# A cross attention step in another order, on five engines

**Profiler page.** One profiled execution on the slowest core, in us unless ns is written; L12 is line 12 of the kernel. 1 busy time (PEld: TensorE's weight loads), 2 busy tenths in 40 slices (PEclk: granted clock), 3 DMA queues, 4 the chain that ended last, 5 costly groups with the idle time before them and its releaser, 6 DMA issues. The chain is left out here.

```text
span 7396.9 us, 99822 instructions
## 1 busy us (share of the span) xinstructions
PE 5328.9 (72%) x32914; PEld 3644.1 (49%) x32914; DVE 4230.5 (57%) x5019; ACT 3291.1 (44%) x5357; POOL 2695.8 (36%) x1959
## 2 busy tenths in 40 slices
PE   6777899858000067888888788788887887885798
PEld 3443688747000054555455455545554554454576
DVE  7888444435989935555555555555555555554212
ACT  5554444411000025555555555555555555553234
POOL 4444000000005715555545554555455455543000
PEclk8888899979555589999899999999998999897899
DMA  0000000030000020000000000000000000000000
GB/s 15 9 9 7 19 9 11 16 92 0 0 0 2 0 67 23 15 24 11 20 20 24 10 20 20 16 18 19 21 11 24 15 24 10 20 14 18 12 9 14
DMA packets 255911, 127.00 MB, mean 17 GB/s; under 512 B 143609, under 2 KB 248529, under 8 KB 253265
## 3 DMA queue, kind: packets, MB, share of 16 engines
q1 hardware_dynamic: 255569, 122.27, 6.1%
HBM read 71.52 MB, written 50.72 MB: 17 GB/s over the span
## 5 line engine op out<-in xcount | busy, mean ns | idle before, releaser
L2466 POOL TENSOR_TENSOR cross_part<-cross_part,cross_sT 128x512 f32<-128x512 f32 (+2 forms) x1280 | 1351.8, 1058 | 979.6 <-ACT cross_sT L2371 899.3
L2531 DVE TENSOR_TENSOR cross_run<-cross_run,cross_ps_s 128x1024 f32<-128x1024 f32 x512 | 624.2, 1219 | 1155.6 <-ACT cross_sT L2363 1155.6
L2189 PE MATMUL cross_ps_s<-cross_qT,cross_kT 64*128 64x256 f32 x6144 | 908.4, 425 | 353.5 <-DVE cross_run L2531 172.6
L2548 DVE TENSOR_TENSOR cross_sT<-cross_sT,cross_ps_m 128x2048 f32<-128x2048 f32 (+1 forms) x512 | 884.1, 1748 | 34.6 <-PE cross_ps_m L2209 30.4
L2189 PEld LDWEIGHTS cross_ps_s<-cross_qT,cross_kT 64*128 64x128 f32 x6144 | 579.2, 199 | 604.8 <-issue 206.2
L2363 ACT ACTIVATE cross_sT<-cross_ps_s 128x1024 f32<-128x1024 f32 x768 | 788.0, 1026 | 122.5 <-PE cross_ps_s L2189 122.3
L2371 ACT ACTIVATE cross_sT<-cross_sT 128x2048 f32<-128x2048 f32 (+1 forms) x512 | 757.8, 1480 | 96.7 <-DVE cross_sT L2548 96.2
L2225 PE MATMUL cross_ps_u<-cross_sT,cross_v 128*64 128x256 f32 (+1 forms) x6144 | 783.1, 408 | 1.2 <-ACT cross_sT L2371 1.2
L1696 PE MATMUL dout_ps<-dout_w,delta_o 128*128 x512 | 63.6, 289 | 794.0 <-DMA dout_w<-in_delta_out_dram 782.6
L2466 POOL TENSOR_TENSOR cross_part<-cross_sT 128x512 f32<-128x512 f32 x256 | 326.8, 1276 | 805.3 <-ACT cross_sT L2371 792.7
L2225 PEld LDWEIGHTS cross_ps_u<-cross_sT,cross_v 128*64 128x64 f32 (+1 forms) x6144 | 446.6, 147 | 318.3 <-issue 106.2
(11 more groups left out here) (362 smaller groups left out, 9838.2 us busy)
## 6 DMA issues: line engine op xcount, KB each, us to landing
skew_rel_dram<-cross_skew SPq DMA_DIRECT2D x16, 1632.0 KB, 5.3
cross_cs<-in_ctx_dram SPq DMA_DIRECT2D x16, 704.0 KB
cross_skew<-skew_rel_dram SPq DMA_DIRECT2D x16, 616.0 KB, 4.7
skew_prob_dram<-cross_pcat SPq DMA_DIRECT2D x16, 616.0 KB, 5.5
ffn_w<-in_ffn_w_dram SPq DMA_DIRECT2D x32, 256.0 KB, 2.8
experts_w<-in_moe_w_dram SPq DMA_DIRECT2D x16, 256.0 KB, 3.0
dproj_wpad<-in_delta_w_dram SPq DMA_DIRECT2D x1, 3000.0 KB, 10.5
cross_pcat<-skew_prob_dram SPq DMA_DIRECT2D x16, 152.0 KB, 3.8
```

The costliest lines, as they stand in the source:

```text
L2189: mm = nc.tensor.matmul(ps_s[g % 2][:, o, i, :], kT[p % 2][rows, kt * P:(kt + 1) * P], qT[rows, p, :], start=True, stop=True)
L2466: nc.gpsimd.tensor_tensor(dst, left, right, ALU.add).then_inc(parted, 1)
L2531: nc.vector.tensor_tensor(run[:, :, :, :], best_yet, ps_s[g % 2][:, :, :, :], ALU.max).then_inc(peaked, 1)
L2548: nc.vector.tensor_tensor(tiles, tiles, bc(ps_m[:, o, :], 1, hi - lo), ALU.add).then_inc(shifted, 1)
```

**Timings so far.**

| what | before |
|---|---|
| median of 3 runs | 7398.26 us |
| lowest and highest | 7397.85 and 7402.38 us |
| profiled execution | 7398.65 us |
| its span | 7396.9 us |
| TensorE matmul busy | 5328.9 us, 72% |
| VectorE busy | 4230.5 us, 57% |
| ScalarE busy | 3291.1 us, 44% |
| GpSimd busy | 2695.8 us, 36% |
| HBM traffic | 17 GB/s over the span |

**Task.**

```python
def _L1_xattn_ref(x, context, Wq, Wk, Wv, Wk_ip, Wv_ip, Wk_ap, Wv_ap, Wo, bo, rel_k, rel_v, alpha, beta):
    H, D, SCALE, TEXT, IMG, MAXREL = 16, 64, 64 ** -0.5, 77, 16, 16
    ...
    ctx_t = context[:, :TEXT]
    ctx_i = context[:, TEXT:TEXT + IMG]
    ctx_a = context[:, TEXT + IMG:]          # 1601 - 93 = 1508 rows
    ...
    sim = jnp.einsum('bihd,bjhd->bhij', q, k) * SCALE
    dist = jnp.clip(jnp.arange(TEXT)[None, :] - jnp.arange(nq)[:, None], -MAXREL, MAXREL) + MAXREL
    sim = sim + jnp.einsum('bihd,ijd->bhij', q, rel_k[dist]) * SCALE
    attn = jax.nn.softmax(sim, axis=-1)
    out = jnp.einsum('bhij,bjhd->bihd', attn, v)
    out = out + jnp.einsum('bhij,ijd->bihd', attn, rel_v[dist])

    def stream(W_k, W_v, ctx):
        kh = _heads(ctx @ W_k)
        vh = _heads(ctx @ W_v)
        a = jax.nn.softmax(jnp.einsum('bihd,bjhd->bhij', q, kh) * SCALE, axis=-1)
        return jnp.einsum('bhij,bjhd->bihd', a, vh)
    out = out + stream(Wk_ip, Wv_ip, ctx_i) * (jnp.tanh(alpha) + 1.0)
    out = out + stream(Wk_ap, Wv_ap, ctx_a) * (jnp.tanh(beta) + 1.0)
    return out.reshape(b, nq, INNER) @ Wo + bo
```

**Change tried.** On TensorE the six score groups of the pair ahead come first, with the three value pieces and two thirds of the key pieces between them. Then come 8 of 12 tiles of the value product, the small fills, the turn of the maxima, the last key pieces, the spread of the maxima, and the last 4 tiles. The denominators of a pair are made one step later than before. VectorE does its text work after the sixth group and ahead of the query maxima, where it stood at the end of the step. ScalarE's text exponential moves from step 3 to step 4, behind the score copies of that step. GpSimd's product with the far masks and VectorE's sums over them come a step later. The fills and the waits of the context load follow the new order.

```diff
@@ -1751,7 +1751,7 @@
 FROW = P - 1 + NREL
 E_W = P + TEXT - 1
 
-STEP_SCORES, STEP_MAX, STEP_SUB, STEP_EXP, STEP_SUM, STEP_PROB, STEP_FAR = 2, 3, 3, 3, 4, 4, 5
+STEP_SCORES, STEP_MAX, STEP_SUB, STEP_EXP, STEP_SUM, STEP_PROB, STEP_FAR, STEP_SUMS = 2, 3, 3, 4, 4, 4, 5, 6
 SCRATCH = {"skew_rel": (P, CH, E_W), "skew_prob": (P, CH, FROW)}
 
 
@@ -1776,13 +1776,17 @@
 OF_NEXT = [("xt",)] + CONTEXT + pair_keys_of(0) + [("tq", 0), ("tq", 1)] + pair_values_of(0) + pair_keys_of(1)
 
 
-def late_fills(p):
-
-    return pair_values_of((p + 1) % HP)[2:] + (CONTEXT if p == HP - 2 else []) + pair_keys_of((p + 2) % HP)
+def key_fills(p):
+
+    keys = (CONTEXT if p == HP - 2 else []) + pair_keys_of((p + 2) % HP)
+    n = len(keys) // 3
+    return keys[:n], keys[n:2 * n], keys[2 * n:]
 
 
 def step_fills(p):
-    return pair_values_of((p + 1) % HP)[:2] + SMALL.get(p, []) + late_fills(p)
+
+    first, second, third = key_fills(p)
+    return pair_values_of((p + 1) % HP) + first + second + SMALL.get(p, []) + third
 
 
 def by_dve(item):
@@ -2014,7 +2018,8 @@
             def turn(b):
                 more = not isinstance(b, int) or b < B - 1
                 if more:
-                    hold(sp, fill_ps, FILLS.done(b - 1, ("ct", 2)))
+                    hold(sp, fill_ps, max(FILLS.done(b - 1, ("ct", 2)), FILLS.done(b - 1, ("xt",)))
+                         if isinstance(b, int) else FILLS.done(b - 1, ("xt",)))
                     load_ctx(b + 1)
                 skew_scores(b)
                 if not isinstance(b, int) or b:
@@ -2075,6 +2080,8 @@
 
             def turn_context(b, item):
 
+                if item[1] == 0:
+                    pe.wait_ge(ctx_in, 64 * (b + 2))
                 bank = take_bank(b, item)
                 for t in range(4):
                     mm = nc.tensor.transpose(bank[:, t * P:(t + 1) * P], cs[:, 4 * item[1] + t + 1, :], ident[:, :])
@@ -2236,47 +2243,44 @@
                                           skip_group_check=True)
                 mm.then_inc(den_ps, 1)
 
-            def step(b, p, lead, main, fills):
+            def step(b, p, lead, main, small):
 
                 nb, np_ = (b, p + 1) if p + 1 < HP else (b + 1, 0)
-                values, late = pair_values_of(np_), late_fills(p)
-
-                def ahead(g):
-                    if lead:
-                        scores(nb, np_, g)
-
-                ahead(0)
-                ahead(1)
-                make(b, *[f for f in fills if f == values[0]])
-                ahead(2)
-                make(b, *[f for f in fills if f == values[1]])
-                ahead(3)
-                make(b, *[f for f in fills if f not in late and f not in values])
+                nq = nb * HP + np_
+                values, keys = pair_values_of(np_), key_fills(p)
+                if lead:
+                    scores(nb, np_, 0)
+                    scores(nb, np_, 1)
+                    make(b, values[0])
+                if is_real(nq - 2):
+                    denominators(nq - 2)
+                if lead:
+                    scores(nb, np_, 2)
+                    make(b, values[1])
+                    scores(nb, np_, 3)
+                    make(b, values[2])
+                    scores(nb, np_, 4)
+                    make(b, *keys[0])
+                    scores(nb, np_, 5)
+                    make(b, *keys[1])
                 if main:
                     attend(b, p, 0)
-                make(b, *[f for f in fills if f == values[2]])
-                ahead(4)
-                keys = [f for f in fills if f in late and f not in values]
+                make(b, *small)
                 if lead:
-                    make(b, *keys[:-2])
-                ahead(5)
+                    turn_max(nq)
+                    make(b, *keys[2])
+                    spread_max(nq)
                 if main:
                     attend(b, p, 1)
-                if lead:
-                    make(b, keys[-2])
-                    turn_max(nb * HP + np_)
-                    make(b, keys[-1])
-                    spread_max(nb * HP + np_)
-                if main:
-                    denominators(b * HP + p)
 
             def turn(b):
                 for p in range(HP):
-                    step(b, p, not isinstance(b, int) or b < B - 1 or p < HP - 1, True, step_fills(p))
+                    step(b, p, not isinstance(b, int) or b < B - 1 or p < HP - 1, True, SMALL.get(p, []))
 
             make(-1, *[f for f in OF_NEXT if f not in step_fills(HP - 1) or f[0] == "tq"])
-            step(-1, HP - 1, True, False, pair_values_of(0) + pair_keys_of(1))
+            step(-1, HP - 1, True, False, [])
             cycles(pe, turn)
+            denominators(B * HP - 1)
             make(B, *OF_LAST)
 
         def empty(eng, copy, b, item):
@@ -2382,53 +2386,60 @@
                 own.link(nc.scalar.activation(rs[:, :], mv[:, :, 1], ACT.Ln, bias=eps[:, 0:1]))
                 nc.scalar.activation(rs[:, :], rs[:, :], ACT.Exp, scale=-0.5).then_inc(ln_rs, 1)
 
-            def step(b, p, lead, main, fills):
+            def step(b, p, lead, main, small):
 
                 q = b * HP + p
                 nb, np_ = (b, p + 1) if p + 1 < HP else (b + 1, 0)
-                late = late_fills(p)
-
-                def ahead(g):
+                values, keys = pair_values_of(np_), key_fills(p)
+
+                def ahead(g, *fills):
                     if lead:
                         keep_scores(nb, np_, g)
+                        keep(b, *fills)
 
                 def weigh(piece, o):
                     if main:
                         exponential(q, p, piece, o)
 
-                values = pair_values_of(np_)
-                keys = [f for f in fills if f in late and f not in values]
-                if is_real(q - 1):
-                    invert_denominators(q - 1)
                 ahead(0)
                 weigh(0, 0)
                 ahead(1)
                 weigh(0, 1)
-                ahead(2)
-                keep(b, *[f for f in fills if f in values[:2]])
+                if lead:
+                    keep(b, values[0])
+                if is_real(q - 1):
+                    invert_denominators(q - 1)
+                ahead(2, values[1])
                 ahead(3)
-                keep(b, *[f for f in fills if f not in late and f not in values])
                 weigh(1, 0)
-                keep(b, *[f for f in fills if f == values[2]])
+                if lead:
+                    keep(b, values[2])
                 ahead(4)
                 weigh(1, 1)
-                keep(b, *keys[:-2])
-                ahead(5)
-                keep(b, *keys[-2:])
+                if lead:
+                    keep(b, *keys[0])
+                ahead(5, *keys[1])
+                keep(b, *small)
+                if p == STEP_EXP and main:
+                    text_exponentials(b)
+                if lead:
+                    keep(b, *keys[2])
+
+            def text_exponentials(b):
+
+                act.wait_ge(ti_sub, b + 1)
+                nc.scalar.activation(sti[:, :, :, :], sti[:, :, :, :], ACT.Exp).then_inc(ti_exp, 1)
 
             def turn(b):
                 own.restart()
                 for p in range(HP):
-                    step(b, p, not isinstance(b, int) or b < B - 1 or p < HP - 1, True, step_fills(p))
+                    step(b, p, not isinstance(b, int) or b < B - 1 or p < HP - 1, True, SMALL.get(p, []))
                     if p == 0 and is_real(b - 1):
                         ln_inverse_std(b - 1)
-                    if p == STEP_EXP:
-                        act.wait_ge(ti_sub, b + 1)
-                        nc.scalar.activation(sti[:, :, :, :], sti[:, :, :, :], ACT.Exp).then_inc(ti_exp, 1)
                 own.settle()
 
             keep(-1, *[f for f in OF_NEXT if f not in step_fills(HP - 1) or f[0] == "tq"])
-            step(-1, HP - 1, True, False, pair_values_of(0) + pair_keys_of(1))
+            step(-1, HP - 1, True, False, [])
             cycles(act, turn)
             invert_denominators(B * HP - 1)
             ln_inverse_std(B - 1)
@@ -2482,6 +2493,8 @@
                                         ALU.mult)
                 nc.gpsimd.tensor_tensor(pcat[:, :, :, 0:TEXT], sti[:, :, :, 0:TEXT], bc(small[:, 0, :, :], 3, TEXT),
                                         ALU.mult).then_inc(ti_prob, 1)
+
+            def far_probs(b):
                 pool.wait_ge(ti_prob, b + 1)
                 for i in range(2):
                     nc.gpsimd.tensor_tensor(rel[:, i, :, :], pcat[:, 0, :, 0:TEXT], bc(far[:, i, :], 1, CH), ALU.mult)\
@@ -2495,6 +2508,8 @@
                         shift_text(b)
                     if p == STEP_PROB:
                         text_probs(b)
+                    if p == STEP_FAR:
+                        far_probs(b)
 
             cycles(pool, turn)
 
@@ -2575,7 +2590,6 @@
                 nc.vector.tensor_reduce(pcat[:, 1, :, COL_R1], pcat[:, 1, :, 0:TEXT], AX, ALU.add)
 
             def far_sums(b):
```

(44 more changed lines are left out.)

**After the run.** The kernel now needs 2.7% less time.

The changed kernel takes 7199.03 us (median of 4 runs, 7195.78 to 7206.24) where the kernel before takes 7398.06 us. The ratio is 0.9731, with a 95% interval of 0.9714 to 0.9748: 199 us or 2.7% faster.

What follows compares the result with a forecast made beforehand. TensorE, with holes, was taken to bound the cross attention stage; 24 us less 11 us of idle time plus 6 us of clock gave 19 us a batch, 285 us over 15 batches: 7398 to 7110 us, range 7000 to 7240.

Steps and rivals of the forecast that it cites:

- the wait for the best maxima: TensorE, each step: a wait of 0.7 us plus start-up, to be covered by eight value matmul groups.
- The large stall: TensorE idles 8.8 us once a batch behind ScalarE's text exponential, with slow matmuls after; moved a step later, about 9 us go.
- The stalls removed in all: Cross attention stage: large stalls of about 9 + 4 + 3 us and 1 us in each of 8 steps, 24 us a batch.
- the stalls of 4.0 and 2.8 us at the running maximum: TensorE idle in two steps because VectorE's text sums stand ahead of the shifts; counted as about 4 + 3 us removed.
- The stalls added by VectorE's text work ahead of the maxima: Text score additions about 5 us, text sum about 4, far sums about 2, showing where TensorE has little work: 11 us a batch.
- the score additions: VectorE's two text score additions, now ahead of the query maxima, show as about 5 us a batch.
- the balance of 13 us of idle time a batch: Cross attention stage: 24 us of stalls removed less 11 us added leaves 13 us less TensorE idle time a batch.
- 1 us a step of gain from the covered maxima: Wait for the best maxima covered by value matmuls: 1 us gained in each of 8 steps a batch.
- The clock: TensorE's granted clock, 0.92 in the stage, should rise by 0.03 with fewer holes, worth 6 us of 202 busy a batch.

**Why the prediction came true in direction and range, and where it missed.**

The forecast was 7110 us in a range of 7000 to 7240; the kernel took 7199.03 us. The direction and the range held, but the gain was 199 us and not 288, or 12.4 us a batch and not 19.

The main cause of the measured gain is the new order of TensorE's work, with the copies and maxima that go with it: the six score groups first, then two thirds of the value product, the small fills, and the maxima behind them. With that order alone, the text exponential and VectorE's text work at their old places, the kernel took 7181.56 us, 216 us under the kernel before. Within the order, much hangs on the place of the value product: with those eight tiles moved ahead of the sixth score group the changed kernel took 7452.28 us, 253 us more, which is slower than the kernel before. In the change the product stands between the sixth group and the turn of the maxima, and the wait for the best maxima there fell from 83.7 to 8.6 us in the stage, as the forecast had it.

The other two parts, ScalarE's text exponential a step later and VectorE's text work of the text softmax ahead of the query maxima, nearly cancel. The four combinations in the new order, in us:

| | exponential at its old place | exponential in step 4 |
|---|---|---|
| VectorE's text work behind the maxima | 7181.56 | 7088.12 |
| VectorE's text work ahead of the maxima | 7215.03 | 7199.03 (the change) |

Point by point:

- The large stall. The forecast took the stall at the text exponential, once a batch, as the largest term: 9 us of idle time, plus slow clock. It was there (8.84 us, 141.4 us in the stage) and it went. But its worth depends on the rest: moving the exponential gave 75 us in the old order, 93 us in the new order with the text work behind the maxima, and 16 us, near the noise, with the text work ahead of them. In the last case the text maximum comes early enough that GpSimd's subtraction keeps ScalarE waiting 3.03 us instead of 8.01, so the stall is largely gone without the move.
- The stalls removed in all, forecast as 24 us a batch. Four kinds of waits fell by 361 us, 22.6 us a batch, and the others, most of them ahead of fills, by 97 us, so 28.6 us a batch in all. This term was about right and somewhat small. One part of it had another cause than forecast: the stalls of 4.0 and 2.8 us at the running maximum were put down to VectorE's text work ahead of the shifts, and their end to its move. With this text work back behind the query maxima and the exponential in step 4, the longest wait for the running maximum was 2.2 us, so the new order took off most of these two by itself.
- The stalls added by VectorE's text work ahead of the maxima, forecast as 11 us a batch, of which 5 for the score additions. The wait at the spread of the maxima is 120.3 us in the stage, 7.5 us a batch; the two additions take 1.4 us each, and in that step VectorE also waited 4.1 us for the last text scores. With this text work back behind the maxima the kernel took 7088.12 us, so placing it ahead costs 111 us. The step was right in kind, and too large: 111 us are 6.9 us a batch.
- The step that failed is the balance of 13 us of idle time a batch; measured were 7.8 (124.3 us in the stage). It had no term for a new wait of the fifth score group: the forecast counted 1 us a step of gain from the covered maxima and nothing against it. In the changed kernel the six groups follow each other closely, and the copy of the third group stands in ScalarE's program behind two exponentials of 1.9 us, a value copy of 0.6 and two denominator activations of 0.4 us each. The running maximum and then the fifth group follow from it: 1.8 us in nearly every step, 213.5 us in the stage, 13.3 us a batch. With that one copy put ahead of the value copy and the denominators the kernel took 7036.34 us, 163 us less than the change. That is more than the 89 us by which the forecast missed: with this wait taken off the time lies 74 us below the forecast, so the other terms together promised too little. Two errors of opposite sign partly cancelled, which was luck. The Trainium skill, in "TensorE: Matmul & The Clock Gate", section "Architectural detail: the array is 16× 32×32, not 1× 128×128", says that ScalarE and VectorE take their queues strictly in order; the trace agrees, as the copy at 4114.18 us had its scores since 4111.08 us and started only behind the second denominator activation, which began at 4113.86 us.
- The clock, forecast to rise by 0.03 and to give 6 us a batch. It rose from 0.92 to 0.95, and TensorE was busy 75.7 us less, 4.7 us a batch. The Trainium skill, in "TensorE: Matmul & The Clock Gate", section "Part 1: The HAM clock gate", says that the slower state is the default and that work lifts it; the trace agrees as far as it goes, with eight score matmuls in 2.08 us behind a hole of 8.84 us and in 1.13 us in a dense stretch.

What wasn't told apart is how much the parts of the new order bring by themselves, other than the place of the value product: the denominators and the far masks made a step later, the value pieces between the score groups, and VectorE's small fills ahead of the query maxima. All stand in the kernel that took 7181.56 us. TensorE's wait for GpSimd's totals, 55.9 us in the stage, is gone in the change, and the step that had the far sums became 3.4 us shorter; that the later denominators and far masks did this is not shown.

**What to carry to other kernels.**

When engines run in step, the gain of one moved piece has to be measured with the rest of the order in place: the same move was worth 75, 93 or 16 us. In this kernel long work of the bottleneck engine was best placed over its longest round trip through other engines (253 us), and short work of the others that nothing urgent hangs on behind the copy that frees the bottleneck's next buffer (163 us). When an order is made denser, walk through each other engine's program once for the new tightest loop; a copy that stood behind 1.4 us of other work there cost 163 us, more than the 75 or 93 us that the large stall was worth.

**What the hardware showed beyond that.**

The same short wait is sometimes followed by the slow clock level and sometimes not. Two fifth score groups in the kernel after, timeline of TensorE:

```profile
4007.91 1.14 PE L2196 MATMUL cross_ps_s<-cross_qT,cross_kT 64*128 64x256 f32 x8 [1.80 <-ACT cross_sT L2367]
...
4064.97 1.98 PE L2196 MATMUL cross_ps_s<-cross_qT,cross_kT 64*128 64x256 f32 x8 [1.80 <-ACT cross_sT L2367]
```

Both waited 1.80 us, and in the 10 us ahead of each TensorE did the same work at the same distances. The first then took 1.14 us and the second 1.98 us, which is near the 2.08 us of the slow level (1.2 GHz) that the rows show behind the 8.84 us hole. So what follows one such wait can't be read from the wait.

Summed over the stage, idle time and busy time moved together. From the kernel before to the kernel after, 124 us less of idle time came with 76 us less of busy time, part of it behind the long hole. From the kernel after to the one with eight value tiles ahead of the sixth score group, in which no wait is longer than 4.6 us, 143 us more of idle time came with 107 us more of busy time for nearly the same number of matmul records (21527 and 21553). How much of it hangs on the shortest waits, no run here tells apart.
